# Batch-norm statistics of a 1x1 convolution from its input's matrix of products

## The edit

The mean and the variance of a channel `w . x` follow from the inputs alone: the mean is `w . mean(x)`, and the mean of its square is `w' G w`, with `G` the 128x128 matrix of mean products of the inputs. The new kernel transposes each 128x128 piece of `res` on TensorE, copies it to `gx` in SBUF beside a column of ones (ScalarE), and accumulates `gx' gx`, 128 x 129, in one PSUM bank over all 256 pieces; the column of ones gives the sums. At the end it multiplies `G` by the 128x256 weights, multiplies the result by the weights element by element on VectorE, and sums over the partitions with a matmul by ones. The loop on TensorE is written out in full, and products run three chunks behind the transposes. The second stage is unchanged.

```diff
+        gx = sb("gx", [P, 4, TILES // 2, C + 1], scope=gx_scope)
...
+        gram = scratch[:, 0:C + 1]
+        prod = scratch[:, 256:256 + MLP]
...
 # ScalarE
             with act.Fori(0, CHUNKS // 4) as i:
-                for s in range(3):
-                    act.wait_ge(ms_full, i * 8 + 2 * s + 2)
+                for s in range(4):
+                    act.wait_ge(gt_full, i * 4 + s + 1)
+                    act.wait_ge(gx_free, i * 4 + s + 1)
                     act.sem_inc(act_chain, 1)
-                    copy(xap[:, s, 0, :], res[:, bass.ds(i * (4 * N512) + s * N512, N512)]).then_inc(xap_hi, 1)
+                    copy(gx[:, s, :, 0:C], bank(s).rearrange("p (t c) -> p t c", c=C)).then_inc(gx_ready, 1)
...
 # TensorE
-            with pe.Fori(0, CHUNKS // 4) as i:
-                for s in range(4):
-                    if s < 3:
-                        pe.wait_ge(xap_lo, i * 3 + s + 1)
-                    for half in range(2):
-                        pe.wait_ge(ms_free, i * 8 + 2 * s + half + 1)
-                        o = bank(2 * (s % 2) + half)
-                        if s < 3:
-                            ins = hidden_half(s, half, o)
-                        else:
-                            ins = mm(o, mlp1[:, half * P:(half + 1) * P], res[:, bass.ts(i * 4 + s, N512)], start=True, stop=True)
-                        ins.then_inc(ms_full, 1)
+            def chunk_in(n, s):
+
+                pe.wait_ge(gx_ready, n + 1)
+                for t in range(4):
+                    ins = nc.tensor.transpose(bank(s)[:, t * P:(t + 1) * P], res[:, n * N512 + t * P:n * N512 + (t + 1) * P], ident)
+                ins.then_inc(gt_full, 1)
+
+            def products(n, s, first=False, last=False):
+
+                pe.wait_ge(gx_ready, n + 5)
+                for t in range(4):
+                    ins = mm(ps[:, 4, 0:C + 1], gx[:, s, t, 0:C], gx[:, s, t, :], start=first and t == 0, stop=last and t == 3)
+                ins.then_inc(gx_free, 1)
+
+            pe.wait_ge(xa1_ready, 2 + B)
+            pe.wait_ge(la_norm, B)
+            pe.wait_ge(xa4_st, 64 * 4)
+            pe.wait_ge(xa3_st, 64 * 4)
+            pe.wait_ge(gx_ones, 1)
+            for n in range(CHUNKS + 3):
+                if n >= 3:
+                    products(n - 3, (n - 3) % 4, first=n == 3, last=n == CHUNKS + 2)
+                if n < CHUNKS:
+                    chunk_in(n, n % 4)
+            pe.wait_ge(gram_ready, 1)
+            mm(ps[:, 5, 0:MLP], gram[:, 0:C], mlp1[:, :], start=True, stop=True).then_inc(prod_full, 1)
+            for half in range(2):
+                mm(ps[:, 6, half:half + 1], mlp1[:, half * P:(half + 1) * P], gram[:, C:C + 1], start=True, stop=True)
+            pe.wait_ge(prod_ready, 1)
+            for half in range(2):
+                ins = mm(ps[:, 6, 2 + half:3 + half], prod[:, half * P:(half + 1) * P], gx[:, 0, 0, C:C + 1], start=True, stop=True)
+            ins.then_inc(m_full, 1)
...
 # VectorE
-            with dve.Fori(0, CHUNKS // 2) as i:
-                for k in range(4):
-                    dve.wait_ge(ms_full, i * 4 + k + 9)
-                    v.bn_stats(bn_m[:, k % 2, bass.ts(i * 2 + k // 2, 6)], bank(k)).then_inc(ms_free, 1)
-            dve.wait_ge(ms_free, 4 + 2 * CHUNKS)
-            for h in range(2):
-                link(v.bn_aggr(mv[:, 4 + h, :], bn_m[:, h, :]))
+            dve.wait_ge(xa4_st, 64 * 4)
+            v.memset(gx[:, :, :, C:C + 1], 1.0).then_inc(gx_ones, 1)
+
+            dve.wait_ge(gx_free, 4 + CHUNKS)
+            ts_(gram[:, :], ps[:, 4, 0:C + 1], 1.0 / (B * HW), None, ALU.mult).then_inc(gram_ready, 1)
+            dve.wait_ge(prod_full, 1)
+            tt(prod[:, :], ps[:, 5, 0:MLP], mlp1[:, :], ALU.mult).then_inc(prod_ready, 1)
+            dve.wait_ge(m_full, 1)
+            link(v.tensor_copy(mv[:, 4:6, 0], ps[:, 6, 0:2]))
+            link(tt(mv[:, 4:6, 1], mv[:, 4:6, 0], mv[:, 4:6, 0], ALU.mult))
+            link(tt(mv[:, 4:6, 1], ps[:, 6, 2:4], mv[:, 4:6, 1], ALU.subtract))
             spread(mv[:, 4:6, 1], 4, n=2)
...
 # GpSimd
-            with pool.Fori(0, CHUNKS // 4) as i:
-                link.loop(i, 3)
-                for s in range(3):
-                    n = i * 4 + s
-                    pool.wait_ge(xap_hi, i * 3 + s + 1)
-                    link.alone()
-                    g.tensor_tensor(xap[:, s, 1, :], res[:, bass.ts(n, N512)], f32(xap[:, s, 0, :]), ALU.subtract).then_inc(xap_lo, 1)
-            link.leave(CHUNKS // 4)
```

More of the change, by code:

```diff
@@ L244, in build @@
         xap_scope.close()
+        gx_scope = ExitStack()
+        gx = sb("gx", [P, 4, TILES // 2, C + 1], scope=gx_scope)
+        gx_scope.close()
         x2 = cs("x2", [P, 2, HW])
@@ L265, in build @@
         gc = scratch[:, 0:2 * XM * 33]
-        bn_m = scratch[:, 0:12 * CHUNKS].rearrange("p (k n) -> p k n", k=2)
+        gram = scratch[:, 0:C + 1]
+        prod = scratch[:, 256:256 + MLP]
         bn_pa = cs("bn_pa", [P, CHUNKS * 6])
@@ L316, in build @@
         xap_hi, xap_lo = sem("xap_hi"), sem("xap_lo")
-        ms_full, ms_free = sem("ms_full"), sem("ms_free")
+        gt_full, gx_ready, gx_free, gx_ones, gram_ready, prod_full, prod_ready, m_full = (sem(n) for n in (
+            "gt_full", "gx_ready", "gx_free", "gx_ones", "gram_ready", "prod_full", "prod_ready", "m_full"))
         h_full, h_relu = sem("h_full"), sem("h_relu")
@@ L1059, in hidden @@
                         if half == 0:
-                            pe.wait_ge(xap_lo, b * 2 + (CHUNKS * 3 // 4 + c + 1))
+                            pe.wait_ge(xap_lo, b * 2 + (c + 1))
                         hidden_half(c, half, bank(2 * half + c)).then_inc(h_full, 1)
@@ L1330, in _ @@
             dve.sem_inc(pa_free, 4)
-            dve.sem_inc(ms_free, 4)
-            dve.sem_inc(ms_full, 8)
+            dve.sem_inc(gx_ready, 4)
+            dve.sem_inc(gx_free, 4)
             dve.sem_inc(sum_ready, 1)
@@ L1576, in image_low @@
                 for c in range(2):
-                    dve.wait_ge(xap_hi, b * 2 + (CHUNKS * 3 // 4 + c + 1))
+                    dve.wait_ge(xap_hi, b * 2 + (c + 1))
                     tt(xap[:, c, 1, :], res[:, bass.ts(b * 2 + c, N512)], f32(xap[:, c, 0, :]), ALU.subtract).then_inc(xap_lo, 1)
```

## The program it belongs to

```python
def bn(x):
    m = x.mean(axis=(0, 2, 3), keepdims=True)
    v = ((x - m) ** 2).mean(axis=(0, 2, 3), keepdims=True)
    return (x - m) * lax.rsqrt(v + EPS)
...
x_att = jnp.concatenate([xa1, xa2, xa3, xa4], axis=1)      # (32, 128, 32, 32)
return x + conv(jax.nn.relu(bn(conv(x_att, mlp_w1))), mlp_w2)
```

## The kernel as it stood

| what | value |
|---|---|
| median of 3 runs | 2836.67 us (2836.43 to 2840.63) |
| the profiled execution: its time, its span | 2844.57 us, 2842.8 us |
| mean granted clock of TensorE over the span | 0.928 |
| busy over the span: PE, DVE, ACT, POOL | 86%, 69%, 39%, 50% |
| 128x512 `bn_stats` from PSUM (L1567) | 128, mean 697 ns |
| 128x512 ScalarE activation from PSUM (L842) | mean 597 ns |
| TensorE busy and its granted clock, 480 to 485 us | 0.00 us, 0.50 |
| the same, 485 to 490 us | 2.99 us, 0.50 |
| the same, 490 to 495 us | 5.00 us, 0.70 |
| the same, 495 to 580 us | all of it, 1.00 |
| the same, 585 to 590 us | 0.00 us, 0.86 |
| the same, 590 to 595 us | 2.54 us, 0.50 |

### Profiler output for the unedited kernel

The page is one execution under the profiler, slowest core; times in us unless marked ns, Lnnn a source line. Parts: engine busy times, 40 slices in busy tenths (PEclk is TensorE's granted clock), DMA queues, the critical chain, the costliest instruction groups (busy, mean ns, idle before and its releaser), DMA issues. The chain is left out here.

```text
span 2842.8 us, 53922 instructions
## 1 busy us (share of the span) xinstructions
PE 2451.4 (86%) x16096; PEld 2073.7 (73%) x16096; DVE 1965.7 (69%) x4134; ACT 1112.9 (39%) x1600; POOL 1407.8 (50%) x1257
## 2 busy tenths in 40 slices
PE   3779731979969999999999999999959999999955
PEld 0222211757757999999999999999958888888944
DVE  4899975966656676666766666767626777777843
ACT  3654443357742333333333333333313333333423
POOL 1775511656653454555445455544444566655620
PEclk9888955999988999999999999999979999999965
DMA  8451636012224000000000000000003222222258
GB/s 195 115 134 73 263 76 135 0 45 74 74 102 185 18 16 12 15 17 17 17 17 15 12 16 17 15 13 14 10 10 96 73 72 76 74 63 65 79 188 302
DMA packets 86642, 199.63 MB, mean 70 GB/s; under 512 B 21185, under 2 KB 26309, under 8 KB 85504
## 3 DMA queue, kind: packets, MB, share of 16 engines
q1 hardware_dynamic: 57344, 133.12, 15.9%
q10 hardware_dynamic: 10752, 33.04, 3.7%
q0 software_dynamic: 18432, 32.34, 3.4%
HBM read 100.58 MB, written 96.99 MB: 70 GB/s over the span
## 5 line engine op out<-in xcount | busy, mean ns | idle before, releaser
L1970 POOL DMA_INDIRECT slots_x<-xg,sslot x256 | 254.0, 992 | 503.6 <-DVE sslot L1722 366.7
L1131 PE MATMUL ps<-va,pt 128*128 128x129 f32 x4096 | 498.0, 274 | 0.0
L842 ACT ACTIVATE pt<-ps 128x512 f32<-128x512 f32 x512 | 299.7, 597 | 482.9 <-PE ps L930 468.6
L1131 PEld LDWEIGHTS ps<-va,pt 128*128 128x128 f32 x4096 | 480.6, 191 | 3.5
L1994 POOL DMA_INDIRECT y_tok<-ye,ids x320 | 322.1, 1006 | 240.2 <-DVE ye L1785 144.9
L1665 DVE TENSOR_REDUCE nmax<-ps 128x1 f32<-128x1024 f32 x256 | 305.6, 1214 | 14.7 <-PE ps L1142 11.8
L1241 PE MATMUL ps<-w_sb,hm 128*128 128x128 f32 x2560 | 304.1, 278 | 0.0
L1241 PEld LDWEIGHTS ps<-w_sb,hm 128*128 128x128 f32 x2560 | 297.7, 195 | 0.1
L928 PE MATMUL ps<-qt,xt 128*128 128x256 f32 x1024 | 295.7, 289 | 1.5 <-DVE qt L1730 1.4
L930 PE MATMUL ps<-qt,xt 128*128 128x256 f32 x1024 | 288.7, 282 | 0.0
L929 PE MATMUL ps<-qt,xt 128*128 128x256 f32 x1024 | 288.5, 282 | 0.0
(11 more groups left out here) (306 smaller groups left out, 5410.7 us busy)
## 6 DMA issues: line engine op xcount, KB each, us to landing
slots_x<-p SPq DMA_DIRECT2D x80, 288.0 KB, 2.2
xe<-slots_x SPq DMA_DIRECT2D x80, 288.0 KB, 2.8
xin<-in_x SPq DMA_DIRECT2D x32, 512.0 KB, 3.3
y_tok<-zeros SPq DMA_DIRECT2D x64, 256.0 KB, 2.1
hm<-y_tok SPq DMA_DIRECT2D x32, 512.0 KB, 4.8
out<-ot ACTq DMA_DIRECT2D x32, 512.0 KB, 4.6
xc<-in_x SPq DMA_DIRECT2D x48, 256.0 KB, 5.6
res<-xc SPq DMA_DIRECT2D x32, 256.0 KB, 6.6
```

Source lines behind the costliest of these rows:

```text
L842: nc.scalar.activation(pt[:, qq % 2, 2 * kp:2 * kp + 2, :], ps[:, 4 + kp % 2, :].rearrange("p (k n) -> p k n", k=2), ACT.Exp).then_inc(exp ...
L1131: ins = mm(ps[:, 6 + q % 2, 0:C + 1], pt[:, q // 2 % 2, k, q % 2 * P:(q % 2 + 1) * P], va[:, k, :], start=(k == 0), stop=(k == TILES - 1))
L1970: g.indirect_dma_start(slots_x, bass.IndirectOffsetOnAxis(sslot[:, k:k + 1], 0), xg[:, k, :], None, bounds_check=SLOTS - 1, oob_is_err=Fal ...
```

## A guess before measuring

It took TensorE and VectorE as nearly level in the statistics stage, with TensorE needing 5.9 us per four chunks. Savings of 10.5 + 1.7 + 1.5 + 0.7, about 14 us, gave 2822.5 us, range 2816 to 2830.

## On the chip

Change in run time: -0.34%.

| | before | after |
|---|---|---|
| median | 2840.63 us, 7 runs (2833.92 to 2844.72) | 2831.25 us, 7 runs (2826.54 to 2831.98) |
| ratio, 95% interval | | 0.9966 (0.9952 to 0.9979) |
| profiled execution: time, span | 2844.57, 2842.8 us | 2826.72, 2824.9 us |
| last input landed | 484.71 us | 480.98 us |
| first matmul of the stage | 487.01 us | 481.30 us |

The kernel became faster by 9.4 us, and the interval leaves 6.0 to 13.6 us. (The 7 runs of the kernel before include the three of the first table; the other four have a median of 2842.3 us.) The two spans differ by 17.9 us, but that is no measure of the change: 3.7 us lie ahead of the stage, which the diff doesn't touch.

What follows compares the result with a forecast made beforehand.

Steps and rivals of the forecast that it cites:

- the relief of VectorE: Statistics stage before: VectorE's statistics and their banks set the pace; halving them cuts matmuls 5 us or more; no chance given.
- a chunk costs 1.31 us: New statistics loop on TensorE: four transposes at 0.105 us plus eight product records at 0.111 us per chunk.
- the start comes 1.7 us earlier: Opening of the statistics stage: first matmul comes 1.7 us earlier, as nothing need be split first.
- the tail is 1.5 us shorter: End of the statistics stage: scaled copy, products, multiply and small VectorE steps take 3.2 us for 4.7.
- a clock that stays up across the shorter pause of TensorE: Before the next stage: a shorter TensorE pause may save up to 1.4 us by its clock; half counted, 0.7 us.
- the stage before is 107.75 us long: Kernel before, last input's landing to second stage's first matmul: forecast for its repeat as 107.75 us within 0.5.
- the rest of the kernel only moves earlier: Everything outside the statistics stage was claimed to shift earlier only, with no gain or loss counted.
- bubbles in the new loop: At the 128 switches between transposes and products, bubbles could eat part of the gain; 0.05 us a chunk is 3 us.

## Looking back

### Why the prediction was off

The main cause of the gain is TensorE's own time in the statistics stage. Four chunks took it 5.91 us before and take it 4 x 1.33 = 5.32 us now; over 64 chunks, with the opening, the matmuls span 87.9 us and not 97.5. That is 9.6 us of the 13.5 that the stage lost between the two traces; the rest is an earlier start (2.0) and a shorter tail (1.9). When every product was issued twice in the changed kernel, the stage grew by 57.0 us and a chunk to 2.22 us, so nothing is hidden behind another engine. When VectorE's statistics read half their columns in the kernel before, the turn of four chunks stayed at 5.91 us and the ratio was 1.0004 (0.9993 to 1.0014), so the relief of VectorE, the most plausible rival, was worth nothing.

- Forecast: a chunk costs 1.31 us and the matmuls 87 us, 10.5 us less than before. It is 1.33 us and 87.9 us, 9.6 us less. The spacing of 129-column products elsewhere in the trace (0.111 us) held. That of transposes was read a little low, as 0.105 us: seven took 0.93 us, which less the last one's record of 0.27 us is 0.66 for six spacings, 0.11. With 0.11 the chunk is 1.33 us, so the switches between transposes and products cost nothing.
- Forecast: the start comes 1.7 us earlier and the tail is 1.5 us shorter. They are 2.0 and 1.9 us.
- Forecast: 0.7 us from a clock that stays up across the shorter pause of TensorE. It did not happen. TensorE still paused 3.85 us ahead of the next stage (7.96 before), and that began in a stretch with a granted clock of 0.63, its first record 0.77 us long, as before (0.76 us). From its first matmul to the attention stage's first maximum it took 267.1 and 267.0 us after, 267.2 and 266.9 before.
- Forecast: the stage before is 107.75 us long. That was the longer of its two traces: the other had 106.3 us, since the clock rose sooner after the first matmul. That takes up to 1.4 us from the gain.
- Forecast: the rest of the kernel only moves earlier. This step failed. The attention stage took 1199.0 and 1198.9 us after, and 1196.7 and 1197.4 us before. VectorE idles at the start of its loop there with nothing to wait for, 38.3 us in 13 turns before and 47.6 after, and after the change TensorE then waits for VectorE (13 times, 4.1 us). The change had made VectorE's program ahead of that loop 11 instructions shorter. With 11 one-column `memset`s put back, where VectorE is idle anyway, the idle time was 37.3 us and the attention stage 1197.0 us. The Trainium skill, Runtime: NRT & Kernel Launch, section Instruction fetch mechanics, says that a taken branch to code that isn't in the fetched pages stalls until it has been fetched. The traces agree that far: there is idle time at the loop's start that no semaphore ends, 38.3 or 47.6 us, and it moves with the code's place. They don't show a fetch itself.
- So the sum was 12 to 13.5 us in the stage less about 2 us in attention, some 10 to 11.5 us, against the 14.2 forecast and the 9.4 measured (6.0 to 13.6; 10.2, 7.1 to 13.4, when the changed kernel was run again). The timing can't tell 10 from 12 us.
- The predicted time of 2822.5 us, range 2816 to 2830, missed the 2831.25 us for a second reason. It was counted down from the median of three runs, 2836.67 us; later runs of the same kernel had medians of 2840.63 (7 runs) and 2840.36 us (29 runs). Of the 8.7 us between forecast and result, about 4 are this and about 5 the gain. The range allowed for bubbles in the new loop and not for the starting point, though the 29 single runs of one kernel lie up to 14 us apart.

What stays open: why the length of VectorE's program decides where its attention loop loses time. With 53 instructions more in the kernel before, the idle time at the loop's start was 3.2 us in 13 turns and not 38.3, but VectorE idled 0.26 and not 0.15 us ahead of one statistics of each steady turn, TensorE waited for the maxima behind it, and the stage took 1199.7 us. No run tells what VectorE does in either pause.

### What to carry to other kernels

Where two engines look level, ask for each what a turn costs if the other were free: here VectorE idled 19.1 us, most of it for TensorE, and one group of TensorE's loads 3.6 us for VectorE, and only halving VectorE's work, after which a turn still took 5.91 us, showed that TensorE's alone counted. The spacing of back-to-back records (start of one run to the start of the next) gave the price of a new TensorE loop within 2% (1.31 us for 1.33), where the duration of one record, 0.27 us, is more than twice too high. When a change shortens one engine's program, compare also the untouched loops behind it, stage by stage over two traces of each kernel: a shift of 2 us in 1197 repeated in the traces, while the times could not show it.

### What the hardware showed that I had not expected

- VectorE idled 2.7 to 3.1 us at the start of each steady turn of its attention loop, 13 times, with nothing to wait for; with its program 11 instructions shorter it was 3.6 to 3.9 us, with those put back 2.75 to 3.06 us, and with 53 more than at first about 0.25 us (3.2 us in 13 turns).
- The rise of TensorE's clock after a pause didn't come at a fixed time after the first matmul. Two traces of the same kernel begin the stage at 487.01 and 485.04 us, after pauses of 66 and 63 us; the matmuls' records fell to full-clock length 5.7 and 2.7 us later, the granted clock of 485 to 490 us was 0.50 and 0.71, and the stage took 107.75 and 106.34 us.
